# A state-space layer and an attention layer on one core: first stacks loaded beside the last scans, and another order within a scan step

## Chip, core and metric

One core of a Trainium2 chip runs the whole program. The metric is the device time of one execution in microseconds (us), here the median of three runs. PE is TensorE, DVE VectorE, ACT ScalarE, POOL GpSimd; SP is SyncE, whose queue issues all transfers.

## What is computed

x has 4 batches of 1024 tokens of 128 values. Two blocks follow each other, each with layer norms ahead and behind and a residual: a selective state-space layer, and attention with a mixture of eight experts. Cut to what the change touches:

```
x1 = x  + layernorm(ssm(layernorm(x)))
x2 = x1 + layernorm(ffn(layernorm(x1)))
ssm:  xx, res = split(x @ in_w.T);  xx = silu(conv(xx) + conv_b)
      dt, B, C = split(xx @ xproj_w.T);  delta = softplus(dt @ dt_w.T + dt_b)
      for t: state = exp(delta*A) * state + delta*B*xx;  y = sum_n(C * state)     # 16 states n per channel
      out = ((y + xx*D) * silu(res)) @ out_w.T
ffn:  h = x + softmax(q k / sqrt(8)) v @ wo.T      # 16 heads of 8, on rmsnorm(x)
      out = h + sum over the two chosen of 8 experts
```

## The kernel before

The 256 channels of the first layer are two halves of 128 partitions. For each of 4 batches, half and state there is one **step**: 32 steps a batch, 128 in all. In step j PE broadcasts a row of B into `psB` (L487) and one of C into `psC` (L493); DVE multiplies `psB` by `du` (L780) and runs the scan over 1024 tokens (L785) with the decay `dA` that ACT made (L635, three slots); ACT copies C to `cbc` (L643); POOL multiplies the state by it (L397); PE adds the 16 states of a half into `psY` (L501). PE broadcasts one step ahead, ACT makes decays two ahead, PE's sums lag two.

All else of that layer is laid between the steps by hand, at pair numbers n = 0 to 15 (after steps 2n and 2n+1). `PRODUCTS` says what PE makes at which n and ACT empties a pair later: turn, conv, gate, rows and delta of the next batch, and out, rturn, q, k and v of the batch before. DVE's share is in `other_work` (L724): `gated` (L715: add from `psY`, then multiply by the gate) at n = 8 and 0; `centre` (a sum at L707, a centring at L708) at `norm_x`, `NORM_Y`, `NORM_F` and `mean_square` (L713) one n later, with ACT's square (L614) between them; the split of the rows of B and C into bf16 parts at `SPLIT` (L757 to L760, with two casts); the last operation of `delta` (L766) at n = 13 and 14. POOL adds roots, multiplies and residuals (L345 to L379).

q and k leave as three bf16 parts each (ACT L575, L576, L620; POOL L384, L387), stored to `scratch` by SP (L320); batch 2's middle and lowest parts come behind the last scan, with v of batch 2 between the last sums of states. Batch 3's norms, q, k and v are made in the attention block, and its parts there (POOL L965, L969).

The attention block works on 16 **quads** of four heads. For each, 18 transfers (L899) fill `q_stack` and `k_stack` (four slots; rows 64 to 127 are cleared first). 64 **pieces** (PE L1021, reduced by DVE at L1191) give row maxima; their parts go as a **shift** into three rows of `q_stack` (L905); then 16 units of scores (L1037), exponentials (L1143) and values (L1047), with the pieces of later quads between (20 pieces ahead). In the first quad there is nothing to overlap: DVE clears slot 0 (L1233, L1234), does nine of the fourteen steps of the last norm (L1158 to L1179), then the 64 pieces with the other five, then 20 pieces of quad 1. SP's order there: stacks 0, v, stacks 1, the six stores of batch 3's parts, shift 0, stacks 2 and 3, the expert weights (L920), then shift i and stacks i + 3 in turn. Blocks end when every engine and the last awaited transfer are done.

## Time and profile before

| | us |
|---|---|
| runs | 1894.87 median of 3 (1891.70 to 1899.12) |
| profiled execution | 1891.12, its span 1889.3 |
| scans, first to last | 56.9 to 625.1 |
| attention block, first instruction | 657.15 |
| first scores | 742.98 |
| experts begin | 1536.1 |
| PE / DVE / ACT / POOL busy | 1694 / 1458 / 1035 / 480 |

```profile
PE   5798798898878458999999999999999879999997
...
DVE  2979998998999387888888888888885335555555
ACT  3768577767756203666666666666667522222221
POOL 2756666866777434000000000000000100000000
PEclk9898998998998757999999999999999969999999
```

Each digit is the busy share, in tenths, of one of 40 equal slices of 47.2 us (9: 90% or more; PEclk: the granted clock of TensorE in tenths of its full speed). Busy shares tell which engine a stage leans on; what a change is worth is read from the waits of that stage. A timeline row is start, length, engine, line, operation, output <- inputs, shapes, count, and in brackets the idle time ahead of it with what ended it. Rows merged under a count are given from the first start.

### The profile page before, as it was taken

The page shows a single profiled execution, that of the slowest core. Times are in us where ns is not written, and L with a number is a line of the kernel's source. Part 1 is how long each engine was busy: PE and PEld are TensorE (multiplying, and loading weights), DVE is VectorE, ACT ScalarE, POOL GpSimd, SP SyncE. Part 2 cuts the span into 40 slices and gives each one's busy share as a digit, 9 for nine tenths or more (in the row PEclk, how much of TensorE's full clock was granted, in tenths as well). Part 3 has the DMA queues.
Part 4 walks back from the last instruction along what each step waited for, and adds up shares of the span by engine and source line. Part 5 has one row for each costly group of instructions (what it writes and reads, how often), then busy time and mean ns, then how long its engine had stood idle before and what let it go on. Part 6 is the DMA issues. An engine that isn't in the chain of part 4 may idle for free. (4 is left out here: it accounts for less than half of the span.)

```text
span 1889.3 us, 20341 instructions
## 1 busy us (share of the span) xinstructions
PE 1694.4 (90%) x7632; PEld 725.4 (38%) x7632; DVE 1458.1 (77%) x2014; ACT 1035.4 (55%) x1289; POOL 480.0 (25%) x273
## 2 busy tenths in 40 slices
PE   5798798898878458999999999999999879999997
PEld 2233333433333212333333333333332456666665
DVE  2979998998999387888888888888885335555555
ACT  3768577767756203666666666666667522222221
POOL 2756666866777434000000000000000100000000
PEclk9898998998998757999999999999999969999999
DMA  2000000000000132411111111111000000000000
GB/s 69 1 1 1 0 1 0 29 17 0 28 17 1 45 83 73 101 23 25 28 28 26 25 25 28 30 23 25 12 1 2 1 1 0 6 6 7 12 6 12
DMA packets 32361, 38.60 MB, mean 20 GB/s; under 512 B 7040, under 2 KB 19592, under 8 KB 32264
## 3 DMA queue, kind: packets, MB, share of 16 engines
q1 hardware_dynamic: 32264, 37.31, 9.1%
q8 instruction: 60, 0.98, 0.2%
q14 instruction: 37, 0.30, 0.1%
HBM read 26.94 MB, written 9.96 MB: 20 GB/s over the span
## 5 line engine op out<-in xcount | busy, mean ns | idle before, releaser
L1191 DVE TENSOR_REDUCE mpiece<-banks 128x1 f32<-128x512 f32 x1024 | 639.9, 683 | 92.8 <-PE banks L1021 89.7
L1143 ACT ACTIVATE probs<-psS 128x1024 f32<-128x1024 f32 x512 | 496.2, 1021 | 252.0 <-PE psS L1037 251.6
L1021 PE MATMUL banks<-k_stack,q_stack 96*128 96x512 bf16 x1024 | 366.1, 397 | 47.1 <-DMA k_stack<-scratch 37.0
L397 POOL TENSOR_TENSOR state<-state,cbc 128x1024 f32<-128x1024 f32 x128 | 308.9, 2419 | 165.7 <-DVE state L785 151.6
L1037 PE MATMUL psS<-q_stack,k_stack 128*128 128x512 bf16 x1024 | 305.6, 381 | 4.1 <-DMA q_stack<-m_parts 3.0
L785 DVE TENSOR_TENSOR_SCAN state<-dA,psB 128x1024 f32<-128x1024 f32 x128 | 292.7, 2287 | 4.4
L1047 PE MATMUL banks<-probs,vq 128*32 128x512 f32 x2048 | 273.3, 605 | 0.0
L501 PE MATMUL psY<-state,ident 128*128 128x512 f32 x512 | 261.5, 636 | 3.0 <-POOL state L397 2.0
L1487 ACT ACTIVATE gate<-psA 128x512 f32<-128x512 f32 x128 | 76.4, 597 | 255.5 <-PE psU L1459 255.5
L1021 PEld LDWEIGHTS banks<-k_stack,q_stack 96*128 96x128 bf16 x1024 | 81.7, 97 | 349.4 <-DVE mpiece L1191 247.0
L635 ACT ACTIVATE dA<-delta,a_neg 128x1024 f32<-128x1024 f32 x128 | 146.8, 1147 | 85.1 <-DVE state L785 84.8
L1524 DVE TENSOR_TENSOR hT<-gate,psU 128x512 f32<-128x512 f32 x128 | 88.0, 688 | 120.4 <-ACT gate L1487 120.4
L981 POOL COPY vq<-v_all 128x256 f32<-128x256 f32 x16 | 6.3, 400 | 666.9 <-PE banks L1047 666.9
L780 DVE TENSOR_TENSOR psB<-du,psB 128x1024 f32<-128x1024 f32 x128 | 155.3, 1213 | 22.8 <-PE psB L487 22.7
L643 ACT ACTIVATE cbc<-psC 128x512 f32<-128x512 f32 x256 | 140.3, 593 | 42.6 <-PE psC L493 37.7
L1037 PEld LDWEIGHTS psS<-q_stack,k_stack 128*128 128x128 bf16 x1024 | 98.4, 101 | 124.7 <-ACT probs L1143 20.0
L501 PEld LDWEIGHTS psY<-state,ident 128*128 128x128 f32 x512 | 105.3, 207 | 90.2 <-issue 73.7
L1459 PE MATMUL psA<-rT,w 128*128 128x512 f32 x256 | 133.9, 605 | 5.0 <-DVE hT L1524 4.2
L1469 PEld LDWEIGHTS psD<-w,hT 128*128 128x128 f32 x1024 | 124.2, 192 | 30.3 <-issue 30.3
L1459 PE MATMUL psU<-rT,w 128*128 128x512 f32 x256 | 132.8, 600 | 0.0
L487 PE MATMUL psB<-stack,sel 96*128 96x512 bf16 x256 | 82.4, 406 | 53.5 <-DVE state L785 48.6
L1469 PE MATMUL psD<-w,hT 128*128 128x128 f32 x1024 | 124.5, 275 | 0.0
(194 smaller groups left out, 1333.0 us busy)
## 6 DMA issues: line engine op xcount, KB each, us to landing
q_stack<-scratch SPq DMA_DIRECT2D x144, 64.0 KB
k_stack<-scratch SPq DMA_DIRECT2D x144, 64.0 KB
scratch<-parts SPq DMA_DIRECT2D x36, 128.0 KB
out<-xs SPq DMA_DIRECT2D x8, 256.0 KB, 2.3
scratch_v<-conv_w SPq DMA_DIRECT2D x6, 256.0 KB, 2.0
v_all<-scratch_v SPq DMA_DIRECT2D x3, 512.0 KB, 8.9
scratch<-probs SPq DMA_DIRECT2D x6, 256.0 KB
w<-in_w1T SPq DMA_DIRECT2D x1, 1024.0 KB, 11.5
```

The lines of the kernel that those rows point to most:

```text
L397: nc.gpsimd.tensor_tensor(state[:, j % STATES, :], state[:, j % STATES, :], cbc[:, j % CSLOTS, :], ALU.mult).then_inc(hc_ready, 1)
L501: last = nc.tensor.matmul(psY[:, half(c)], ident[:], state[:, j % STATES, half(c)], start=(j % NS == 0), stop=(j % NS == NS - 1))
L635: nc.scalar.activation(dA[:, j % SLOTS, :], delta[:, b % 2, h, :], ACT.Exp, scale=a_neg[:, h, n:n + 1]).then_inc(dA_ready, 1)
L780: nc.vector.tensor_tensor(psB[:, j % 2, :], du[:, b % 2, h, :], psB[:, j % 2, :], ALU.mult).then_inc(dBu_ready, 1)
L785: nc.vector.tensor_tensor_scan(state[:, j % STATES, :], dA[:, j % SLOTS, :], psB[:, j % 2, :], 0.0, ALU.mult, ALU.add).then_inc(scans, 1)
L1021: nc.tensor.matmul(next_slot(), q_stack[0:KM, s, h, q * P:(q + 1) * P], k_stack[0:KM, s, h, half * HB:(half + 1) * HB], start=True, stop=T ...
L1037: last = nc.tensor.matmul(psS[:, pair, g * HB:(g + 1) * HB], k_stack[:, s, h, kt * P:(kt + 1) * P], q_stack[:, s, h, half * HB:(half + 1) ...
L1047: last = nc.tensor.matmul(psO[32 * g:32 * g + 32, :], vq[:, i % 2, kt, g, :], probs[:, u % 2, pair, (g % 2) * HB:(g % 2 + 1) * HB], start= ...
L1143: nc.scalar.activation(probs[:, u % 2, pair, :], psS[:, pair, :], ACT.Exp, scale=SCALE).then_inc(exp_done, 1)
L1191: nc.vector.reduce_max(mpiece[:, i % 2, n:n + 1], next_slot(), AX).then_inc(slot_emptied, 1)
L1459: last = nc.tensor.matmul(dst[:, i, :], w[:, e, i * P:(i + 1) * P], rT_blocks[:, blk, :], start=True, stop=True)
L1469: last = nc.tensor.matmul(psD[:, g % 2, q, :], hT[:, g % 2, i, q * P:(q + 1) * P], w2[:, g % E, i, :], start=(i == 0), stop=(i == NI - 1))
```

## The change

Five things change; arithmetic is the same but for the order of a few norm operations.

1. `early` is room of [128, 2, 2, 1024] fp32 made outside both blocks. In the scans it is `delta[0]` and `du[0]` (even batches); it is also slot 0 of the ring of stacks. At n = 2 of the last batch POOL clears its rows (three memsets), and SP, behind the stores of batch 1's parts, issues quad 0's 18 transfers.
2. In the last batch rturn, q, k, v run at n = 10 to 13 in place of 12 to 15, the three norms of batch 2 one n earlier, and all parts of batch 2 within n = 13 to 15; nothing of them is left behind the scans. `norm_x` goes from n = 0 to 1.
3. A step of DVE is product, `beside_scan`, scan, `behind_scan`. Beside: the norms' sums (the sum of squares at step 2n + 3 ahead of that scan, where it was behind it). Behind: centring, add, gating one step after the add, the split in three steps with one cast of 64 rows in place of two of 32, `delta`. ACT's and POOL's places in a step stay.
4. In the attention block DVE begins with one mean and the pieces; POOL centres, multiplies and adds, ACT squares, DVE keeps the sums (at pieces 7, 29, 40, the second mean at 21). Turn, q, k and v move from pieces 32 to 50 to pieces 52 to 69, the 20 pieces of quad 1 following in the same loop.
5. Batch 3's parts live in `attn` and `sqr`; their middle parts are made by ACT after units 3 and 4 of quad 0. SP's order: v, stacks 1, shift 0, stacks 2, the six stores, stacks 3, the expert weights.

```diff
--- before.py
+++ after.py
...
+def load_stack_pair(sp, scratch, i, pair, stack_in):
...
+    for t, stack in enumerate(pair):
+        for x in range(3):
+            for y in range(3):
+                r = (x * 3 + y) * HD
+                src = scratch[i, t, x if t == 0 else y].rearrange("(h d) t -> d h t", d=HD)
+                sp.dma_start(stack[r:r + HD], src).then_inc(stack_in, 16)
...
+def early_stacks(early):
+    return [early[:, t].bitcast(BF16).rearrange("p h (g t) -> p (h g) t", t=L) for t in range(2)]
...
+        delta = [early[:, 0], sb("delta", [P, NH2, L])]
+        du = [early[:, 1], sb("du", [P, NH2, L])]
...
+        LAST_PRODUCTS = {
+            0: PRODUCTS[0],
+            2: PRODUCTS[2],
+            10: (("rturn", 0), ("rturn", 1)),
+            11: PRODUCTS[13],
+            12: PRODUCTS[14],
+            13: PRODUCTS[15],
+        }
...
-        RTURN, QS, KS = 12, 13, 14
...
-        GATE, NORM_Y, NORM_F, NORM_R, SPLIT, DELTA = (8, 0), 4, 7, 9, 11, (13, 14)
+        DELTA = (13, 14)
         SUBTRACT = {14: (0, 0), 15: (0, 1), 0: (1, 2), 1: (1, 3)}
         MIDDLE = {15: (0, 0), 0: (1, 1), 1: (1, 2), 2: (1, 3)}
         LOWEST = {0: (1, 0), 1: (1, 1), 3: (1, 2), 4: (1, 3)}
...
+        ADD_1, GATE_1, ADD_0, GATE_0 = 1, 2, 17, 18
...
+            return 3 if b == B - 1 else 4
...
+            return 6 if b == B - 1 else 7
...
+            return 8 if b == B - 1 else 9
...
+        SPLIT, DELTA_AT = (23, 24, 25), (27, 29)
...
+            return 10 if b < 0 else 1
...
+            return 2 * norm_x(b) + 1
...
+            return 2 * norm_x(b) + 1
...
+            return 2 * norm_x(b) + 3
...
+        LAST_SUBTRACT = {13: (0, 1), 14: (2, 3)}
+        LAST_MIDDLE = {13: (0, 1), 14: (2, 3)}
+        LAST_LOWEST = {14: (0, 1), 15: (2, 3)}
...
+                    if b == B - 3:
+                        sp.wait_ge(early_set, 3)
+                        sp.wait_ge(parts_stored, 16 * 3 * 2 * NB)
+                        load_stack_pair(sp, io["scratch"], 0, early_stacks(early), stack_in)
+                sp.wait_ge(stack_in, STACKED)
...
+                    if b == B - 1 and n == EARLY:
+                        pool.wait_ge(scans, b * STEPS)
...
+                        nc.gpsimd.memset(qs[64:KX].bitcast(F32), 0.0).then_inc(early_set, 1)
...
+                        nc.gpsimd.memset(ks[64:KM].bitcast(F32), 0.0).then_inc(early_set, 1)
...
+                        nc.gpsimd.memset(ks[KM:KX].bitcast(F32), ONES).then_inc(early_set, 1)
...
-                for n in range(3):
-                    middle_parts(n, B)
...
+                def mean(src):
...
+                    begin_norm()
+                    nc.vector.reduce_sum(ssum[:], src, AX).then_inc(mean_ready, 1)
...
+                def centre(src, k):
...
+                    dve.wait_ge(mean_ready, k)
                     nc.vector.scalar_tensor_tensor(out=cen[:], in0=bc(ssum, QT), scalar=-1.0 / DIM, in1=src,
                                                    op0=ALU.mult, op1=ALU.add).then_inc(cen_ready, 1)
...
-                def other_work(n, b, before, after):
...
-                    if 0 <= b < B and n == GATE[0]:
-                        gated(b, 0)
-                    if before and n == GATE[1]:
-                        gated(prev, 1)
...
+                def beside_scan(s, b, before, after):
...
+                    if later < B and s == X_MEAN(b):
...
+                        mean(xs[:, later * QT:(later + 1) * QT, :])
...
+                    if before and s == 2 * norm_f(b) + 1:
+                        dve.wait_ge(x1_ready, prev + 1)
+                        mean(xs[:, prev * QT:(prev + 1) * QT, :])
...
+                    if later < B and s == X_SQUARE(b) or before and s - 3 in (2 * norm_y(b), 2 * norm_f(b), 2 * norm_r(b)):
                         mean_square()
...
+                def behind_scan(s, b, before, after):
...
+                    if later < B and s == X_CENTRE(b):
+                        centre(xs[:, later * QT:(later + 1) * QT, :], means)
+                    if before and s == 2 * norm_y(b) + 1:
+                        centre(osb, means)
...
+                    if 0 <= b < B and s == ADD_0:
+                        add_du(b, 0)
+                    if before and s == ADD_1:
+                        add_du(prev, 1)
+                    if 0 <= b < B and s == GATE_0:
+                        gate(b, 0)
+                    if before and s == GATE_1:
+                        gate(prev, 1)
...
+                        if s == SPLIT[0]:
...
-                            st = stack[:, nxt % 2, :]
-                            ch.chain(nc.vector.tensor_tensor(rows, rows, st, ALU.subtract))
-                            for r in (32, 64):
-                                ch.chain(nc.vector.tensor_copy(st[r:r + 32, :], rows[r:r + 32, :]))
-                            nc.vector.tensor_tensor(st[64:96, :], rows[64:96, :], st[64:96, :], ALU.subtract).then_inc(stack_ready, 1)
...
+                            nc.vector.tensor_tensor(rows[BOTH_ROWS], rows[BOTH_ROWS], st[BOTH_ROWS], ALU.subtract).then_inc(rows_ready, 1)
+                        if s == SPLIT[1]:
...
+                            nc.vector.tensor_copy(st[BOTH_ROWS], rows[BOTH_ROWS]).then_inc(rows_ready, 1)
+                        if s == SPLIT[2]:
...
+                            nc.vector.tensor_tensor(st[LOWEST_ROWS], rows[LOWEST_ROWS], st[LOWEST_ROWS], ALU.subtract).then_inc(stack_ready, 1)
+                        if s in DELTA_AT:
...
                 for b in range(B):
-                    for n in range(NS):
...
+                    for step in range(STEPS):
...
+                        dve.wait_ge(bB_done, j + 1)
+                        nc.vector.tensor_tensor(psB[:, j % 2, :], du[b % 2][:, h, :], psB[:, j % 2, :], ALU.mult).then_inc(dBu_ready, 1)
+                        beside_scan(step, b, b >= 1, b + 1 < B)
+                        dve.wait_ge(dBu_ready, j + 1)
+                        dve.wait_ge(dA_ready, j + 1)
+                        if j >= STATES:
+                            dve.wait_ge(y_done, j - STATES + 1)
+                        nc.vector.tensor_tensor_scan(state[:, j % STATES, :], dA[:, j % SLOTS, :], psB[:, j % 2, :],
+                                                     0.0, ALU.mult, ALU.add).then_inc(scans, 1)
+                        behind_scan(step, b, b >= 1, b + 1 < B)
+                add_du(B - 1, 1)
+                gate(B - 1, 1)
...
+        homes = [attn[:, 2], attn[:, 3], sqr[:]]
+        parts = [home.rearrange("p q d -> p (q d)").bitcast(BF16)[:, c * L:(c + 1) * L] for home in homes for c in range(2)]
...
+        stacks = [early_stacks(early)] + [(q_stack[:, i], k_stack[:, i]) for i in range(RING - 1)]
...
-        NORMS_FIRST = 9
-        NORMS_AT = {8: (9,), 16: (10, 11), 20: (12,), 28: (13,)}
-        TURN_AT, Q_AT, K_AT, V_AT = 32, 38, 44, 50
+        SQUARES_AT = (7, 29, 40)
+        MEAN_AT = 21
+        TURN_AT, Q_AT, K_AT, V_AT = 52, 57, 63, 69
...
-                    if i:
...
+                        sp.wait_ge(ring_set, i * SET)
+                    load_stack_pair(sp, scratch, i, stacks[i % RING], stack_in)
...
-                load_stacks(0)
...
                 load_stacks(1)
+                load_shift(0)
+                load_stacks(2)
                 for t in range(2):
                     sp.wait_ge(parts_ready, t + 1)
                     for x in range(3):
-                        sp.dma_start(scratch[LASTB * PER:, t, x], parts[t][:, x, :]).then_inc(parts_stored, 16)
-                load_shift(0)
-                for i in range(2, RING):
-                    load_stacks(i)
+                        sp.dma_start(scratch[LASTB * PER:, t, x], part(t, x)).then_inc(parts_stored, 16)
+                load_stacks(3)
                 for dst, src in expert_loads:
                     sp.dma_start(dst, src).then_inc(expert_load, 16)
                 for i in range(NQUAD - RING):
                     load_shift(i + 1)
                     sp.wait_ge(pv_done, (i + 1) * NB)
+                    if i + RING == LASTB * PER:
+                        sp.wait_ge(parts_stored, STORED)
                     load_stacks(i + RING)
                 for i in range(NQUAD - RING + 1, NQUAD):
                     load_shift(i)
...
+                def clear_q(i):
...
+                    nc.gpsimd.memset(stacks[i][0][64:KX].bitcast(F32), 0.0).then_inc(ring_set, 1)
...
+                def clear_k(i):
...
+                    nc.gpsimd.memset(stacks[i][1][64:KM].bitcast(F32), 0.0).then_inc(ring_set, 1)
...
+                    nc.gpsimd.memset(stacks[i][1][KM:KX].bitcast(F32), ONES).then_inc(ring_set, 1)
...
+                def centre(k, src):
+                    pool.wait_ge(mean_ready, k)
+                    nc.gpsimd.tensor_tensor(cen[:], src, bc(ssum, QT), ALU.subtract).then_inc(cen_ready, 1)
...
-                set_slot(0)
+                centre(1, fb)
+                pool.wait_ge(cen_ready, 1)
+                clear_q(1)
                 root(1)
-                set_slot(1)
+                nc.gpsimd.tensor_tensor(cen[:], cen[:], bc(rstd, QT), ALU.mult).then_inc(normed, 1)
+                pool.wait_ge(normed, 1)
+                nc.gpsimd.tensor_tensor(xb, cen[:], xb, ALU.add).then_inc(normed, 1)
+                pool.wait_ge(normed, 2)
+                centre(2, xb)
+                pool.wait_ge(cen_ready, 2)
+                clear_k(1)
                 root(2)
+                nc.gpsimd.tensor_tensor(fb, cen[:], bc(rstd, QT), ALU.mult).then_inc(normed, 1)
+                pool.wait_ge(normed, 3)
                 nc.gpsimd.memset(vq[:], 0.0).then_inc(const, 1)
                 pool.wait_ge(const, 1)
+                root(3)
+                nc.gpsimd.tensor_tensor(xn[:], fb, bc(rstd, QT), ALU.mult).then_inc(r_ready, 1)
...
                                             base=-32 * g, pattern=[[-1, HD + 1]], channel_multiplier=1).then_inc(const, 1)
                 pool.wait_ge(const, CONST)
-                root(3)
...
+                vq_of(0)
+                vq_of(1)
+                pool.wait_ge(vq_ready, 2)
+                clear_q(2)
+                clear_k(2)
+                for t in range(2):
+                    pool.wait_ge(part1_ready, 2 * t + 2)
+                    nc.gpsimd.tensor_tensor(rest[t], rest[t], part(t, 0), ALU.subtract).then_inc(rest_ready, 1)
+                    pool.wait_ge(rest_ready, t + 1)
+                for t in range(2):
+                    pool.wait_ge(part2_ready, t + 1)
+                    nc.gpsimd.tensor_tensor(part(t, 2), rest[t], part(t, 1), ALU.subtract).then_inc(parts_ready, 1)
+                    pool.wait_ge(parts_ready, t + 1)
+                clear_q(3)
+                clear_k(3)
+                for i in range(2, NQUAD):
+                    vq_of(i)
...
                 pe.wait_ge(stack_in, STACKED)
-                for n in range(NMAX):
+                for n in range(NMAX + LEAD * PACE):
+                    if n == NMAX:
+                        maxima_out(0)
+                        pe.wait_ge(stack_in, 2 * STACKED)
...
                     if n == Q_AT:
...
                     if n == V_AT:
                         v_rows()
-                    piece(0, n)
-                maxima_out(0)
+                    piece(n // NMAX, n % NMAX)
                 pe.wait_ge(const, CONST)
-                pe.wait_ge(stack_in, 2 * STACKED)
-                for n in range(LEAD * PACE):
-                    piece(1, n)
...
+                def square(k, src):
+                    act.wait_ge(cen_ready if k < 3 else normed, k)
+                    nc.scalar.activation(sqr[:], src, ACT.Square).then_inc(squared, 1)
...
+                square(1, cen[:])
+                square(2, cen[:])
+                square(3, fb)
...
-                for t in range(2):
...
-                    nc.scalar.activation(parts[t][:, 1, :], rest[t], ACT.Copy).then_inc(part2_ready, 1)
-                act.wait_ge(parts_stored, STORED)
...
+                        if i == 0 and u in (3, 4):
+                            middle_part(u - 3)
...
+                def mean(k, src):
+                    if k == 2:
+                        dve.wait_ge(normed, 2)
+                    nc.vector.reduce_sum(ssum[:], src, AX).then_inc(means, 1)
+                    dve.wait_ge(means, k)
+                    nc.vector.tensor_scalar(ssum[:], ssum[:], 1.0 / DIM, None, ALU.mult).then_inc(mean_ready, 1)
...
+                def mean_square(k):
+                    dve.wait_ge(squared, k)
+                    nc.vector.reduce_sum(ssum2[:], sqr[:], AX).then_inc(var_ready, 1)
...
+                    if i == 0 and half == 0:
+                        dve.wait_ge(parts_ready, 2)
+                    if i == 2 * PER and half == 0:
+                        dve.wait_ge(parts_stored, STORED)
...
-                nc.vector.memset(q_stack[64:KX, 0].bitcast(F32), 0.0).then_inc(set_v, 1)
-                nc.vector.memset(k_stack[64:KM, 0].bitcast(F32), 0.0).then_inc(set_v, 1)
-                for k in range(NORMS_FIRST):
-                    norm_step(k)
+                mean(1, fb)
                 for n in range(NMAX):
-                    for k in NORMS_AT.get(n, ()):
-                        norm_step(k)
+                    if n == MEAN_AT:
+                        mean(2, xb)
+                    if n in SQUARES_AT:
+                        mean_square(SQUARES_AT.index(n) + 1)
                     pieces(0, n, n + 1)
                 row_maxima(0)
                 maxima_parts(0)
```

## Rows read from the trace of the kernel before

**Rows 1.** Timeline of VectorE in the last scans; columns: start us, us, instruction.
```profile
618.11 1.21 DVE L780 TENSOR_TENSOR psB<-du,psB 128x1024 f32<-128x1024 f32 x1
621.56 1.21 DVE L780 TENSOR_TENSOR psB<-du,psB 128x1024 f32<-128x1024 f32 x1
```
**Rows 2.** Groups by line, VectorE, 66 to 626 us: busy us, mean ns | idle before.
```profile
L780 DVE TENSOR_TENSOR psB<-du,psB 128x1024 f32<-128x1024 f32 x126 | 152.9, 1213 | 22.8 <-PE psB L487 22.7
L713 DVE TENSOR_REDUCE ssum<-sqr 128x8 f32<-128x1024 f32 x11 | 13.4, 1217 | 4.8 <-ACT sqr L614 4.7
L708 DVE SCALAR_TENSOR_TENSOR cen<-ssum,xs 128x1024 f32<-128x1024 f32 x5 | 13.1, 2613 | 0.2
L722 DVE TENSOR_TENSOR sres<-xx,sres 128x1024 f32<-128x1024 f32 x7 | 12.2, 1748 | 0.2
L759 DVE CAST stack<-soft 32x1024 bf16<-32x1024 f32 x6 | 10.2, 1703 | 0.2
...
L708 DVE SCALAR_TENSOR_TENSOR cen<-ssum,conv_w 128x1024 f32<-128x1024 f32 x3 | 7.3, 2440 | 0.1
```
**Rows 3.** Timeline of all engines from the last scan to the attention block.
```profile
625.24 2.35 POOL L397 TENSOR_TENSOR state<-state,cbc 128x1024 f32<-128x1024 f32 x1 [1.09 <-DVE state L785]
...
627.67 3.60 PE L501 MATMUL psY<-state,ident 128*128 128x512 f32 x8
...
631.30 1.28 DVE L719 SCALAR_TENSOR_TENSOR xx<-xx,d_vec,psY 128x1024 f32<-128x1024 f32 x1 [6.21 <-PE psY L501]
...
639.46 0.60 ACT L583 ACTIVATE xf<-psC 128x512 f32<-128x512 f32 x1 [2.28 <-PE psC L472]
...
640.66 3.37 POOL L387 TENSOR_TENSOR parts<-soft,parts 128x512 bf16<-128x512 f32 x3 [9.73 <-ACT parts L620]
641.84 8.36 SPq L320 DMA_DIRECT2D scratch<-parts  x9
657.15 1.80 POOL L940 MEMSET k_stack<- 32x2048 f32 x1 [13.12 <-POOLq L300]
```
**Rows 4.** Timeline of the attention block's start.
```profile
676.40 6.25 PE L1021 MATMUL banks<-k_stack,q_stack 96*128 96x512 bf16 x11 [36.98 <-DMA k_stack<-scratch]
...
729.10 12.03 DVE L1191 TENSOR_REDUCE mpiece<-banks 128x1 f32<-128x512 f32 x20
...
742.98 1.89 PE L1037 MATMUL psS<-q_stack,k_stack 128*128 128x512 bf16 x4 [2.98 <-DMA q_stack<-m_parts]
```
**Rows 5.** Timeline of the last batch around the norm of y (steps 9 to 11).
```profile
533.56 2.35 POOL L397 TENSOR_TENSOR state<-state,cbc 128x1024 f32<-128x1024 f32 x1 [1.08 <-DVE state L785]
...
534.56 2.44 DVE L708 SCALAR_TENSOR_TENSOR cen<-ssum,conv_w 128x1024 f32<-128x1024 f32 x1
...
541.62 2.29 DVE L785 TENSOR_TENSOR_SCAN state<-dA,psB 128x1024 f32<-128x1024 f32 x1
...
543.04 1.06 ACT L614 ACTIVATE sqr<-cen 128x1024 f32<-128x1024 f32 x1
...
544.14 1.22 DVE L713 TENSOR_REDUCE ssum<-sqr 128x8 f32<-128x1024 f32 x1 [0.23 <-ACT sqr L614]
```
**Rows 6.** Timeline: VectorE ahead of the scans, and a delta behind a scan.
```profile
47.96 1.40 DVE L759 CAST stack<-soft 32x1024 bf16<-32x1024 f32 x2
...
328.90 1.20 DVE L766 TENSOR_TENSOR delta<-delta,soft 128x1024 f32<-128x1024 f32 x1
329.12 3.20 POOL L397 TENSOR_TENSOR state<-state,cbc 128x1024 f32<-128x1024 f32 x1 [3.90 <-DVE state L785]
```
**Rows 7.** Timeline of SP's queue and PE in quad 0, and expert loads: landing us.
```profile
756.76 7.38 SPq L920 DMA_DIRECT2D w<-in_w2T  x1
...
783.74 2.04 SPq L905 DMA_DIRECT2D q_stack<-m_parts  x3
...
790.27 0.60 PE L1037 MATMUL psS<-q_stack,k_stack 128*128 128x512 bf16 x2
...
DMA to landing us min/median/max: 2.3/11.5/16.5
```

247 lines of the change are left out of this document (109 added, 138 removed).

## Prediction, made before the result was known

> **What bounds the kernel now.** Four stages follow each other and no two overlap, so each is read by itself: the slices of the page first, then the busy time by stretch. The attention loop (743 to 1490 us) and the experts (to 1889) run with PE at 100%; the change leaves their loops alone. What it touches lies ahead: the scans (57 to 625 us), where VectorE (DVE) is busy for 8 or 9 tenths of nearly every slice, and the hand-over from there to the first scores at 742.98, where nothing is.
>
> In the scans a bare step, one product with B and one scan, starts every 621.56 - 618.11 = 3.45 us [rows 1], and 128 steps make 442 of the 568 us. The rest is DVE's other work and its waits, by the groups of instructions [rows 2]: 22.7 us for PE's broadcast of B, only 4.7 us for ScalarE's (ACT's) squares, and some operations that are much dearer than they need be. Centring from x or xf took 13.1 us for 5 and from conv_w 7.3 us for 3; the gating 12.2 for 7; the cast 10.2 for 6. An operation of DVE on a tile of this size costs 1.22 us where nothing is in its way (the sum of squares, 13.4 for 11).
>
> The hand-over is a chain [rows 3]. The last scan ends 625.1; GpSimd (POOL) multiplies by C to 627.6; PE sums the last states behind the v product, to 631.3; DVE adds and gates; PE projects and ACT empties, at 640.06; then the middle and lowest parts of batch 2 and nine stores, whose issue ends 650.2; the block ends and attention starts at 657.15. From there [rows 4] the first piece of the row maxima waits for quad 0's stacks until 676.40, while DVE clears rows and does nine steps of the last norm. The scores start at 742.98. So from the attention block's start to the first scores it is 85.8 us.
>
> **The change: end of the scan block.** Batch 2's rturn, q, k and v move to steps 21, 23, 25 and 27 of the last batch, and its parts to steps 26 to 31, so ACT's emptying at 640.06 is what ends the block [rows 3]. That removes 657.15 - 640.06 = 17.1 less about 0.8 us of block end. v no longer sits ahead of the last sums: they go 1.8 us earlier if POOL is on time. It isn't quite. Its multiply takes 2.35 us (625.24 to 627.6), so it has 1.1 us spare a step, and now gets 8 subtractions of 1.12 us (x3 in 3.37 [rows 3]) in six steps: 9.0 against 6.6 spare, and the order of them leaves the last multiply about 2.7 us late by my count. I take 0.9 us later for the output: block end at 641.8, that is 15.4 us saved; the ends are 18.2 (POOL on time) and 14. ACT and PE carry the moved products as they do in the earlier batches.
>
> **Early stacks.** Quad 0's rows go into delta[0] and du[0], read last by the scans of batch 2. POOL clears them in step 4 of the last batch: 3 memsets of 1.80 us, the size of the one at 657.15 [rows 3], 5.4 us less 1.1 spare. Its multiply for step 4 then ends 6.7 us after its scan. PE needs it by three steps (10.35) less its own sum (1.8, half of 3.60 [rows 3]) and the broadcast, so by about 8 us, or the broadcast of B four steps on is late. So 0, and up to 3 us if the parts in the steps before it add up. The 18 DMAs run beside scans on an idle queue: SP has only batch 1's parts ahead of them and batch 2's behind, and the latter come 18 steps later.
>
> **Start of attention.** With the stacks there, DVE starts pieces 1.4 us after the block's start (one reduction and a small scaling). The run of reductions is 0.601 us a piece (12.03 for 20 [rows 4]), paced by DVE. From PE's first piece (676.40) to the end of the 84th reduction (729.10 + 12.03) it is 64.7 us, of which 0.7 lie ahead of the first reduction; the change takes three DVE operations of 1.22 us out of it (two multiplies and a square) and adds one mean (1.4): 61.7. The chains on POOL and ACT (up to 2.4 us an operation of this size on POOL, 1.06 on ACT [rows 5]) end ahead of pieces 7, 21, 29 and 40, where DVE asks for them, and of the turn at 52. Quad 1's stacks start after POOL's clears, about 23 us in, and are wanted at piece 64, 47 us in: hidden. PE's wait for the shift, 2.98 us [rows 4], goes, as SP sends it ahead of stacks and stores. Sum: 1.4 + 61.7 = 63.1 us in place of 85.8: 22.7 saved; ends 20 and 24, for stalls of PE's own products that move.
>
> **The new order of a step: what it gives.** Means and squares' sums (one SBUF input) now stand between product and scan, and operations with two SBUF inputs, or a cast, directly behind a scan. Why that matters is seen at one norm [rows 5]: POOL starts its multiply at 533.56, the centring comes at 534.56, and takes until POOL is done: 2.44 us. Where DVE's operation stands directly behind the scan it is first: delta at 328.90 took 1.20, and POOL's multiply 3.20 in place of 2.35 [rows 6]. So behind a scan each costs 1.2: centring 20.4 - 8 x 1.22 = 10.6 us less; gating, by then alone behind its scan, 12.2 - 7 x 1.23 = 3.6 less; one cast a batch in place of two, 10.2 - 3 x 0.7 = 8.1 less (0.70 each for the two ahead of the scans [rows 6]). 22.3 us in all; I take 20, as POOL runs late behind a norm and may hold the scan's end there; the ends are 12 and 24, in which stretches bound by PE take some. Before the first scan one cast less is 0.7 us.
>
> The Trainium skill, page SBUF — State Buffer, section "SBUF: two separate sides", says that VectorE and GpSimd share a port pair as an exclusive lock, given to whichever instruction starts first and held to its end. By that rule all of the 22.3 is to be had wherever POOL is idle at the scan's end, and the trace agrees with 2.44 against 1.20.
>
> **What it costs.** The sum of squares is moved ahead of the scan of its step, but ACT's square is not moved. At that norm [rows 5] the scan before ends 540.4, ACT then makes a decay and two copies of C and squares from 543.04 to 544.1; DVE hid all of this behind the scan of 541.62 and waited 0.23. Now it comes to the sum at 541.6, waits 2.5 us, and only then scans. ACT can't be earlier: its decay needs the slot of the scan that ended at 540.4, and decay, copies and square take the 3.7 us from there. The next product starts a whole scan later, 2.2 us (541.62 to 543.8). There are 11 such sums in the scans (2 for x, 9 for the three norms of three batches); in three of them the gating lay between scan and sum too and hid up to 0.9 us more, some of it a wait of its own: 11 x 2.2 + 3 x 0.3 = 25 us. Ends: 12, if ACT runs ahead half of the time or if PE's lateness of 22.7 us [rows 2] would have taken those 2.2 anyway; 30. The scans thus come out at -0.7 - 20 + 25 = about +4.
>
> **A new wait in the first quad.** The stacks of quad 3 and the expert weights now go after the parts of batch 3, and ACT makes the middle ones after unit 4 of quad 0. A quad takes some 47.3 us (742.98 to 790.27 [rows 4, 7]), a unit 3, so they are ready about 18 us behind the first scores. Before, the last weights (w2) began to issue 13.8 us behind the scores (756.76) and landed 16.5 us later [rows 7]. Now SP has ahead of them the wait to 18, six stores (5.6 by the nine [rows 3]) and 18 loads of a third of a us: w2 begins at about 32 and lands at 48.7. The shift of quad 1, issued at 40.8 (783.74), queues behind it and lands at about 49.5; PE wants it at 47.3 (790.27). Stall 2.2 us; ends 0 and 5. That small transfers wait behind large ones is seen at 742.98, where the shift issued behind the six stores was late.
>
> The Trainium skill, page DMA: Bandwidth & Descriptors, section "Queues, rings and completion order", says that each DMA engine takes the descriptors of a ring in order; this speaks against putting 3 MB ahead of a shift, and by it the 2.2 us stand; were the rings free of each other the term would be 0.
>
> **Sum**, against the profiled execution (span 1889.3, 1891.1 with what lies around it): 1891.1 - 15.4 - 22.7 + 4 + 2.2 = 1859.2. The median of the runs, 1894.9, is 3.8 above that execution, which lies by the lowest of the three; I keep 1859.
>
> **Rivals.** (1) The squares cost nothing, as ACT or the other stalls make room: the scans gain 21 in place of losing 4, 1834. Against it stand the 3.7 us of ACT's work that follow a scan's end [rows 5]. 0.12. (2) The order gains nothing at the port, or POOL, pushed back by DVE each time, makes PE's sums and broadcasts late: the memsets bring POOL to 6.7 us and 8 is the limit, and the three norms of a batch put their roots and multiplies on it too; scans +15 to +20, 1872. 0.13. (3) Slower: POOL's lateness passes the 8 us in each of the 11 norms and in the last steps, and from then each late microsecond is DVE's. To lose the 38 saved it needs more than 38 / 11 = 3.5 us a norm beyond the 2.2; nothing but the memsets adds so much. 0.02. (4) The early load isn't early: SP held by batch 1's parts or the clears, or the maxima of the first quad bound by something new, so that half of the 22.7 stays: 1870. 0.08.
>
> **How the numbers follow.** The forecast's own range, from the ends above, is 1848 to 1868, with 0.65. The range given takes in rivals 2 and 4, and part of rival 1: 1842 to 1873. 0.5% of 1894.9 is 9.5 us, about what a measurement here tells from no change: faster needs under 1885.4. All cases but the third and a tail of the second and fourth are: 0.96 faster, 0.02 same, 0.02 slower.
>
> **What would show it.** Right: the wait for k_stack at the start of attention gone and the last stores of the scan block ahead of its last scan; centring, gating and casts at 1.2, 1.2 and 0.7 us; DVE's wait for squares risen from 4.7 to about 28 us; a PE wait for the shift of quad 1. Wrong: squares waits under 12 us, centring still at 2.4, waits for B above 35 us, or a first score later than 63 us after the block's start.

## The result, and the profile after

The changed kernel takes 1883.4 us (median of 6 runs, 1879.0 to 1886.4), the kernel before 1894.9 beside it (median of 5, 1887.0 to 1899.1; a sixth run, of 9343 us, is left out); the ratio is 0.9946, 95% interval 0.9922 to 0.9971. So it is faster, by 10 to 12 us and not by the 32 to 36 of the forecast, and lies outside the range (1842 to 1873). Its profiled execution spans 1877.2 us against 1889.3. By stage:

| stage | before, us | after, us | difference | forecast |
|---|---|---|---|---|
| start to the first scan | 58.1 | 56.5 | -1.6 | -0.7 |
| first scan to last scan (starts) | 564.7 | 587.9 | +23.2 | +5 |
| last scan to attention block | 34.4 | 15.5 | -18.8 | -15.4 |
| attention block to first scores | 85.8 | 63.7 | -22.2 | -22.7 |
| first scores to the end | 1146.3 | 1153.6 | +7.3 | +2.2 |

The hand-over came as forecast, a little better; the scans and the first quad gave nearly three quarters of it back.

**The scans.** Groups by line on VectorE (DVE), 66 to 648 us, of the changed kernel (busy us, mean ns | idle before it and what ended it), to be held against [rows 2]:

```profile
L904 DVE TENSOR_TENSOR psB<-du,psB 128x1024 f32<-128x1024 f32 x64 | 77.7, 1214 | 9.0 <-PE psB L581 9.0
L904 DVE TENSOR_TENSOR psB<-early,psB 128x1024 f32<-128x1024 f32 x61 | 74.3, 1218 | 26.9 <-PE psB L581 26.9
L812 DVE TENSOR_REDUCE ssum<-sqr 128x8 f32<-128x1024 f32 x11 | 13.4, 1220 | 31.6 <-ACT sqr L708 31.6
L824 DVE TENSOR_TENSOR sres<-xx,sres 128x1024 f32<-128x1024 f32 x7 | 11.8, 1686 | 0.0
...
L807 DVE SCALAR_TENSOR_TENSOR cen<-ssum,xs 128x1024 f32<-128x1024 f32 x5 | 7.8, 1565 | 0.0
L875 DVE TENSOR_TENSOR soft<-soft,stack 64x1024 f32<-64x1024 f32 x3 | 7.6, 2535 | 0.0
...
L807 DVE SCALAR_TENSOR_TENSOR cen<-ssum,conv_w 128x1024 f32<-128x1024 f32 x3 | 4.2, 1401 | 0.0
...
L878 DVE CAST stack<-soft 64x1024 bf16<-64x1024 f32 x3 | 2.0, 658 | 0.0
```

Centring fell from 20.4 to 12.0 us and the cast from 10.2 to 2.0. The gating stayed where it was (12.2 to 11.8), though 1.2 each had been named, and the first subtraction of the split rose from 1.2 to 2.5 us each. The wait for the squares rose from 4.7 to 31.6 us, near the 28 named beforehand; the wait for B rose from 22.7 to 35.9 (9.0 and 26.9), and "above 35" had been named as the sign that the reading was wrong.

**The hand-over.** Timeline of all engines of the changed kernel around the end of the scans, beside [rows 3]:

```profile
643.19 1.21 DVE L904 TENSOR_TENSOR psB<-du,psB 128x1024 f32<-128x1024 f32 x1
...
644.43 2.29 DVE L910 TENSOR_TENSOR_SCAN state<-dA,psB 128x1024 f32<-128x1024 f32 x1
...
645.83 4.65 POOL L491 TENSOR_TENSOR state<-state,cbc 128x1024 f32<-128x1024 f32 x2
...
652.55 1.28 DVE L818 SCALAR_TENSOR_TENSOR xx<-xx,d_vec,psY 128x1024 f32<-128x1024 f32 x1 [5.83 <-PE psY L595]
...
659.09 0.60 ACT L677 ACTIVATE xf<-psC 128x512 f32<-128x512 f32 x1 [1.19 <-PE psC L566]
659.95 1.28 SPq L1033 DMA_DIRECT2D v_all<-scratch_v  x3
...
659.99 0.81 PE L1176 MATMUL banks<-early 96*128 96x512 bf16 x3 [0.94 <-PEq L378]
```

The last product is at 643.19 where it was at 621.56 [rows 1]. POOL's last multiply ends at 650.5, some 1.3 us behind what it would be on time, where 2.7 had been counted. The attention block starts 0.3 us after the last emptying, and PE has its first piece at once, with no wait for stacks. One sign named beforehand did not show: the last six stores of batch 2's parts are issued from 644.8 to 650.3, behind the start of the last scan and not ahead of it; they cost nothing, as the block runs to 659.69. The first scores come 63.7 us after the block's start; later than 63 had been named as a sign of being wrong, and it is so by 0.7. The first scores and the start of quad 1, timeline of PE, compare [rows 4, 7]:

```profile
723.61 1.91 PE L1192 MATMUL psS<-early 128*128 128x512 bf16 x4
...
776.71 1.03 PE L1192 MATMUL psS<-q_stack,k_stack 128*128 128x512 bf16 x2 [6.73 <-DMA q_stack<-m_parts]
```

And SP's queue in between:

```profile
737.55 3.34 SPq L1040 DMA_DIRECT2D scratch<-attn  x4
...
756.42 4.53 SPq L1043 DMA_DIRECT2D w<-in_w3T  x1
761.15 6.02 SPq L1043 DMA_DIRECT2D w<-in_w2T  x1
767.22 6.77 SPq L1029 DMA_DIRECT2D q_stack<-m_parts  x3
```

The stall of quad 1 is there, three times as long as forecast: w2 begins to issue 37.5 us behind the first scores (32 forecast), and the shift behind it needs 6.8 us to issue where it took 2.0 [rows 7].

### The profile page after: what moved, and what is told of

Same layout as the page of the kernel before. It is cut to its first block and busy times, and to the rows that moved or that the text cites. A ratio compares the mean times of both kernels' runs of the same rounds, so it can differ in the third digit from the quotient of the medians.

```text
span 1877.2 us, 20341 instructions
## 1 busy us (share of the span) xinstructions
PE 1702.4 (91%) x7632; PEld 726.9 (39%) x7632; DVE 1429.5 (76%) x1998; ACT 1038.1 (55%) x1292; POOL 507.7 (27%) x284
## 5 line engine op out<-in xcount | busy, mean ns | idle before, releaser
L491 POOL TENSOR_TENSOR state<-state,cbc 128x1024 f32<-128x1024 f32 x128 | 325.0, 2549 | 170.7 <-DVE state L910 160.1
L595 PE MATMUL psY<-state,ident 128*128 128x512 f32 x512 | 269.1, 652 | 6.9 <-POOL state L491 6.3
L1176 PE MATMUL banks<-k_stack,q_stack 96*128 96x512 bf16 x768 | 264.8, 384 | 5.4 <-DVE mpiece L1338 5.1
L1192 PE MATMUL psS<-q_stack,k_stack 128*128 128x512 bf16 x768 | 228.6, 381 | 7.4 <-DMA q_stack<-m_parts 6.7
L1176 PEld LDWEIGHTS banks<-k_stack,q_stack 96*128 96x128 bf16 x768 | 59.9, 96 | 223.5 <-DVE mpiece L1338 173.3
L587 PE MATMUL psC<-stack,sel 96*128 96x512 bf16 x256 | 92.3, 417 | 35.1 <-ACT stack L654 8.0
L1192 PEld LDWEIGHTS psS<-q_stack,k_stack 128*128 128x128 bf16 x768 | 73.0, 101 | 100.7 <-ACT probs L1304 19.7
L1176 PE MATMUL banks<-early 96*128 96x512 bf16 x256 | 99.4, 424 | 8.9 <-DVE mpiece L1338 7.9
```

The source lines that it names most:

```text
L491: nc.gpsimd.tensor_tensor(state[:, j % STATES, :], state[:, j % STATES, :], cbc[:, j % CSLOTS, :], ALU.mult).then_inc(hc_ready, 1)
L587: nc.tensor.matmul(bank, sel[:, NS + n, :], stack[:, b % 2, half(c)], start=True, stop=True).then_inc(bC_done, 1)
L595: last = nc.tensor.matmul(psY[:, half(c)], ident[:], state[:, j % STATES, half(c)], start=(j % NS == 0), stop=(j % NS == NS - 1))
L1176: nc.tensor.matmul(next_slot(), stacks[s][0][0:KM, h, q * P:(q + 1) * P], stacks[s][1][0:KM, h, half * HB:(half + 1) * HB], start=True, st ...
L1192: last = nc.tensor.matmul(psS[:, pair, g * HB:(g + 1) * HB], stacks[s][1][:, h, kt * P:(kt + 1) * P], stacks[s][0][:, h, half * HB:(half + ...
```

## The experiments

In all of them the last scan's start is the reading for the scans. Before it is 622.80, after 644.43. From first to last scan e1, e5 and e9, whose scans are the same, take 550.3 to 553.1 us, so that differences under 3 us are told by no single profile. The first scan itself starts between 55.6 and 59.0 us in kernels with the same work ahead of it. What follows the first scores takes 1153.4 to 1154.0 us in every profile that has SP's order of the changed kernel, so there the medians of whole runs, too, tell what the scans take, to within the 3 us by which the hand-over varies (15.5 to 18.4 from the last scan to the attention block).

**e1: the sum of the squares behind its scan.** All else of the change is kept.

```
 def beside_scan(s, b, before, after):
...
-    if later < B and s == X_SQUARE(b) or before and s - 3 in (...):
-        mean_square()
 def behind_scan(s, b, before, after):
...
+    if later < B and s == X_SQUARE(b) or before and s - 3 in (...):
+        mean_square()
```

> The changed kernel with one line moved: the sum of the squares stands behind the scan of the same step again, not between its product and its scan. Theory A (the sum ahead of its scan is what costs, as ScalarE makes the square only after a decay and two pairs of copies of C): DVE's waits for the squares in the scans fall from 31.6 us to about 5, the steps that hold a sum from 6.6 to 9.2 us to about 4.8, and the last scan starts 24 to 30 us before 644.43, so at about 617; total about 1853. Theory B (what was saved at the port is taken by PE's late broadcast of B, and would be whatever the sum does): the waits for B rise from 36 us to 50 or more, the last scan starts at 630 or later, total 1865 or more.

1845.6 us, ratio 0.9745 (0.973 to 0.976). The last scan in the timeline of e1:

```profile
608.08 2.29 DVE L910 TENSOR_TENSOR_SCAN state<-dA,psB 128x1024 f32<-128x1024 f32 x1
```

Groups of e1 (DVE, 66 to 616 us):

```profile
L904 DVE TENSOR_TENSOR psB<-du,psB 128x1024 f32<-128x1024 f32 x64 | 77.8, 1215 | 8.8 <-PE psB L581 8.7
L904 DVE TENSOR_TENSOR psB<-early,psB 128x1024 f32<-128x1024 f32 x61 | 74.2, 1217 | 22.1 <-PE psB L581 22.1
L812 DVE TENSOR_REDUCE ssum<-sqr 128x8 f32<-128x1024 f32 x11 | 13.3, 1210 | 3.8 <-ACT sqr L708 3.8
L824 DVE TENSOR_TENSOR sres<-xx,sres 128x1024 f32<-128x1024 f32 x7 | 9.4, 1341 | 0.0
...
L875 DVE TENSOR_TENSOR soft<-soft,stack 64x1024 f32<-64x1024 f32 x3 | 4.8, 1613 | 0.0
```

One line moved, and the last scan starts 36.4 us earlier, well over the 24 to 30 expected. The waits for the squares are 27.8 us of it. The rest is what these had pushed about: the waits for B fall by 5.1, gating and subtraction by 5.2 (against that, the adds wait 3.0 us more for `psY`). In the changed kernel both met a multiply of POOL that was late; the dearest gating, timeline of all engines:

```profile
288.63 1.90 POOL L457 TENSOR_TENSOR xf<-cen,rstd 128x1024 f32<-128x1024 f32 x1
288.71 2.90 DVE L824 TENSOR_TENSOR sres<-xx,sres 128x1024 f32<-128x1024 f32 x1
```

Theory A stands, B falls.

**e2: the square early in ScalarE's queue, the sum still ahead of the scan.**

```
 if j + 2 < B * STEPS:
     decay(j + 2)
+if step % 2 == 0:
+    squares_at(n, b)
...
-squares_at(n, b)
 middle_parts(n, b)
```

> The changed kernel, the sum left ahead of its scan, but ScalarE's square put directly behind the first decay of its pair of steps instead of behind both steps' decays and copies. Theory A (the square's place in ScalarE's queue is the whole cost): waits for the squares under 5 us, last scan at about 617, total about 1853, as with the sum moved back. Theory C (a sum ahead of the scan costs by itself, as it delays POOL's multiply and PE behind it): the waits for the squares go but waits for B grow by 10 us or more, last scan at 627 or later. Theory B: last scan at 630 or later.

1850.6 us, ratio 0.9775 (0.976 to 0.979); last scan at 616.01. Groups of e2 (DVE, 66 to 622 us):

```profile
L905 DVE TENSOR_TENSOR psB<-early,psB 128x1024 f32<-128x1024 f32 x61 | 74.2, 1217 | 28.4 <-PE psB L581 28.2
L813 DVE TENSOR_REDUCE ssum<-sqr 128x8 f32<-128x1024 f32 x11 | 13.3, 1210 | 0.0
```

The wait is gone altogether, and 28.4 of the 36.4 us come back (30.8 of 36.7 counted from the first scan); so the square's place in ScalarE's queue is the larger part. Another 5 to 8 us go with the sum's own place (5.0 by the medians, 5.9 from the first scan, 7.9 by the last scan's start): the waits for B are 38.0 us here and 30.8 in e1. Theory C had asked for 10 us more of them and 627 or later; that did not come.

**e6: the kernel before with only the sum ahead of the scan.**

```
-if later < B and n == norm_x(b) + 1 or before and n in (NORM_Y + 1, ...):
+if b < 0 and n == norm_x(b) + 1:
     mean_square()
...
     ... psB[:, j % 2, :], ALU.mult).then_inc(dBu_ready, 1)
+    if step % 2 and (b + 2 < B and n == norm_x(b) + 1 or b >= 1 and n in (NORM_Y + 1, ...)):
+        mean_square()
     dve.wait_ge(dBu_ready, j + 1)
```

> The kernel before with one thing moved: the sum of the squares stands between the product and the scan of the last step of its pair, where it stood behind that scan. Theory A1 (the 2.2 us a norm that the prediction read from the old order are right for that order, and the changed kernel's 3.3 come from its interplay): waits for the squares rise from 4.7 to about 28 us, the last scan starts 24 to 28 us later, at 647 to 651, total about 1917. Theory A2 (the reading of 2.2 was itself too small, what is pushed back on POOL and PE costs in any order): last scan at 655 or later, total 1925 or more.

1925.5 us, ratio 1.0167 (1.0142 to 1.0193). The last scan starts at 656.76. Groups of e6 (DVE, 66 to 660 us):

```profile
L780 DVE TENSOR_TENSOR psB<-du,psB 128x1024 f32<-128x1024 f32 x126 | 152.8, 1213 | 30.3 <-PE psB L487 30.2
...
L713 DVE TENSOR_REDUCE ssum<-sqr 128x8 f32<-128x1024 f32 x11 | 13.4, 1220 | 33.9 <-ACT sqr L614 33.9
```

The last scan is 34.0 us later in the old order too, so A2: the price read from the trace of before was too small, and the new order did not make it. (By whole runs it is 31.6 us, 26.9 to 36.5 by the interval, which alone would not shut out A1's 28; the wait of 33.9 and the last scan do.) Which norms cost it is told by DVE's wait at each of the eleven sums, first in the changed kernel, then in e6:

| steps of | norm x | y | f | r |
|---|---|---|---|---|
| batch 0 | 2.0, 2.6 | | | |
| batch 1 | 3.1, 2.5 | 3.9, 2.4 | 4.0, 4.0 | 2.9, 4.4 |
| batch 2 | | 3.9, 2.4 | 4.0, 3.8 | 2.9, 3.9 |
| batch 3 | | 2.0, 2.6 | 2.0, 2.0 | 0.9, 3.3 |

Counted by the scans' starts, from the scan ahead of a batch's sum for y to the scan ahead of the next sum behind its r, the three norms of batches 1, 2 and 3 cost 10.0, 12.8 and 7.2 us in the changed kernel against e1, and 9.3, 12.9 and 5.7 in e6 against before. So batch 3, in which the prediction read its norm [rows 5], comes to about 2 us a norm, as it said, and batches 1 and 2 to 3 or 4. In the old order y is cheap in every batch; in the changed kernel y of batch 1 waits twice as long as y of batch 3 (timelines of ScalarE and of DVE):

```profile
245.30 0.69 ACT L645 ACTIVATE xx<-psC,conv_b 128x512 f32<-128x512 f32 x1 [2.75 <-PE psC L531]
...
250.95 1.22 DVE L812 TENSOR_REDUCE ssum<-sqr 128x8 f32<-128x1024 f32 x1 [3.88 <-ACT sqr L708]
...
553.57 1.22 DVE L812 TENSOR_REDUCE ssum<-sqr 128x8 f32<-128x1024 f32 x1 [2.01 <-ACT sqr L708]
```

ScalarE works its list in order, and ahead of y's and f's squares in batch 1 stands the emptying of a convolution product of the next batch, for which it waits 2.75 us here and 3.19 at f; the copies of C, the decay and the square come behind it. At r of batch 1 it is something else, seen in the trace of the kernel before (ScalarE and DVE, timeline):

```profile
288.57 1.28 ACT L597 ACT_TABLE_LOAD   x1
...
291.89 1.28 ACT L600 ACT_TABLE_LOAD   x1
293.18 1.15 ACT L635 ACTIVATE dA<-delta,a_neg 128x1024 f32<-128x1024 f32 x1
...
297.19 1.07 ACT L614 ACTIVATE sqr<-xf 128x1024 f32<-128x1024 f32 x1
...
298.29 1.22 DVE L713 TENSOR_REDUCE ssum<-sqr 128x8 f32<-128x1024 f32 x1 [1.56 <-ACT sqr L614]
```

Two table loads and two Silus of the next batch hold ScalarE for 4.6 us; the decay comes late, the copies and the square behind it too, and the sum waits 1.6 us even behind its scan. The last batch has no next one, so a norm read there shows neither of the two.

**e3: all of DVE's other work in the order of before.** Early stacks, moved parts, clears and the single cast are kept; the norm of x is one n earlier again.

```
 for step in range(STEPS):
     ... product ...
-    beside_scan(step, b, b >= 1, b + 1 < B)
     ... scan ...
-    behind_scan(step, b, b >= 1, b + 1 < B)
+    if step % 2:
+        other_work(step // 2, b, b >= 1, b + 1 < B)
```

> The changed kernel with DVE's other work in the order of before: everything after the second scan of a pair, in lumps, the norm of x one pair earlier again. The early stacks, batch 2's moved parts, the clears, the split of the last norm and the one cast in place of two are kept. By the terms of the prediction (order +4 in the scans) the last scan would start at about 640; by the traces, which show the scans 21.6 us longer, it starts at 622 or a little before if the order is the whole of it, total about 1856. If the moved parts and clears cost something of their own, it stays at 626 or later.

1861.0 us, ratio 0.9833 (0.9814 to 0.9852). The last scan starts at 618.16. Groups of e3 (DVE, 66 to 620 us):

```profile
L913 DVE TENSOR_TENSOR psB<-du,psB 128x1024 f32<-128x1024 f32 x64 | 77.7, 1213 | 6.5 <-PE psB L581 6.4
L913 DVE TENSOR_TENSOR psB<-early,psB 128x1024 f32<-128x1024 f32 x62 | 75.3, 1214 | 18.6 <-PE psB L581 18.5
```

The last scan is 4.6 us ahead of before and 26.3 ahead of the changed kernel; by the medians e3 is 22.4 us under the changed kernel, where the scans had lost 23.2. So the order is the loss, and moved parts and clears cost the scans nothing that these runs can tell. Between e3 and e1 lies the new order without the sum: 10.1 us (11.3 from the first scan). That is its lower end, as the profiled run of e3 is the fastest of its four (1854.6); by the medians it is 15.4. In busy time of DVE it saved more, against before: centring 9.4, gating 2.8, cast 8.2 us, less 1.2 for the subtraction; but the waits for B are 30.8 us in e1 and 24.9 in e3.

**e7: centring put where POOL holds the port** (on top of e1: from behind its scan to between the next step's product and scan).

```
 def beside_scan(s, b, before, after):
...
+    if later < B and s - 1 == X_CENTRE(b):
+        centre(xs[:, later * QT:(later + 1) * QT, :], means)
...
 def behind_scan(s, b, before, after):
...
-    if later < B and s == X_CENTRE(b):
-        centre(xs[:, later * QT:(later + 1) * QT, :], means)
```

> The changed kernel with the sum behind its scan and, besides, the 8 centrings of the scans moved from behind a scan to between product and scan of the next step, where POOL's multiply is running. If the port is what made centring dear, each takes 2.3 us or more in place of 1.4 (11.0 us for 8 with the centring behind the scan), and the last scan starts 8 us or more after 608.08. If centring costs the same 1.2 to 1.4 there, the gains of the new order come from something else, and the last scan moves by under 3 us.

1847.9 us (two runs), ratio 0.9755 (0.9723 to 0.9786); last scan at 611.57. Groups of e7 (DVE, 66 to 615 us):

```profile
L807 DVE SCALAR_TENSOR_TENSOR cen<-ssum,xs 128x1024 f32<-128x1024 f32 x5 | 12.8, 2554 | 0.0
...
L807 DVE SCALAR_TENSOR_TENSOR cen<-ssum,conv_w 128x1024 f32<-128x1024 f32 x3 | 6.6, 2214 | 0.0
```

19.4 us for 8 in place of 11.0: 2.4 each, as where it met POOL's multiply before. That is what the Trainium skill, page SBUF — State Buffer, section "SBUF: two separate sides", says of the shared port, that whichever instruction starts first holds it to its end, and this trace agrees. But the 8.4 us of DVE's time move the last scan by only 3.5 (2 by the medians), little more than profiles of the same scans differ by, and the expectation of 8 missed. The port decides the cost of the operation, not what the operation costs the kernel.

**e10 and e11: does PE swallow the rest?** e1 and e3 with one of the convolution's four taps; the other three are left out. One run each.

```
-for t in range(KC):
-    last = nc.tensor.matmul(bank, tap_w[:, t, ...], ..., start=(t == 0), stop=(t == KC - 1))
+for t in range(KC - 1, KC):
+    last = nc.tensor.matmul(bank, tap_w[:, t, ...], ..., start=True, stop=True)
```

> The changed kernel with the sum behind its scan, and only the last of the convolution's four taps computed (three are left out, so PE has 2.8 us less per conv bank in the scans). To be read against the same cut with the old order. The new order saved some 19 us of VectorE's busy time, but only 10.1 us of the scans. If PE's late broadcasts, queued behind its products, swallow the rest, the waits for B fall from 30.8 to some 12 us here and the two kernels with one tap lie 15 us or more apart at the last scan. If they stay 10 us apart, something else takes it.

> The same cut (one tap of the convolution in place of four) with DVE's other work in the order of before. Waits for B fall from 25 to some 10 us, last scan at about 603; 15 us or more behind the new order with one tap if PE swallows the new order's gain, about 10 if not.

Last scans at 586.13 and 600.88, first scans at 46.58 and 45.72: the two lie 14.8 us apart, 15.6 from the first scan, where with four taps it is 10.1 and 11.3. Waits for B, groups of DVE in e10 (66 to 589 us):

```profile
L904 DVE TENSOR_TENSOR psB<-du,psB 128x1024 f32<-128x1024 f32 x64 | 77.7, 1214 | 6.1 <-PE psB L581 6.0
L904 DVE TENSOR_TENSOR psB<-early,psB 128x1024 f32<-128x1024 f32 x59 | 71.7, 1216 | 15.7 <-PE psB L581 15.6
```

and in e11 (66 to 604 us):

```profile
L913 DVE TENSOR_TENSOR psB<-du,psB 128x1024 f32<-128x1024 f32 x64 | 77.6, 1213 | 5.3 <-PE psB L581 5.2
L913 DVE TENSOR_TENSOR psB<-early,psB 128x1024 f32<-128x1024 f32 x59 | 71.5, 1213 | 11.6 <-PE psB L581 11.6
```

With one tap the two lie 4.3 to 4.7 us further apart than with four. That would be the part of the gain which the convolution's matmuls swallowed, but it is not shown: each distance is that of two single profiles, that of e3 is a fast one, and by whole runs e3 and e1 lie 15.4 us apart and e11 and e10 16.4. The waits for B fell by 9 and not by 19; the largest left in e10 are 4.7 us at step 16 of batch 0, 4.0 at its steps 26 to 28, and 2.7 at step 27 of batches 1 and 2, behind other products, and for these no run was made.

One more thing differs between these kernels. The clock granted to TensorE, mean from the first to the last scan (1 is its full speed, 0.5 the lower of its two levels), is 0.93 before, 0.92 in the changed kernel, 0.90 in e6, 0.96 in e1, 0.94 in e2 and e3, and with one tap 0.93 (e10) and 0.92 (e11). One matmul of a broadcast takes 0.38 us at full speed and 0.63 at the lower level, so some of each difference in the waits for B may be the clock's; no run here holds it fixed.

**e4: the shift of quad 1 ahead of the expert weights.**

```
+load_shift(1)
 for dst, src in expert_loads:
     sp.dma_start(dst, src).then_inc(expert_load, 16)
 for i in range(NQUAD - RING):
-    load_shift(i + 1)
+    if i:
+        load_shift(i + 1)
```

> The changed kernel with the shift of quad 1 sent ahead of the expert weights on SP. PE's wait for that shift (6.7 us) is gone, nothing else changes: total 6 to 7 us under the changed kernel, about 1871 for the profiled execution. If the weights' place is not its cause (the row maxima of quad 1 themselves late), the wait stays over 3 us.

1876.3 us, ratio 0.9908 (0.9888 to 0.9928), 7.1 under the changed kernel's median. Timeline of e4, SP's queue:

```profile
763.62 2.06 SPq L1029 DMA_DIRECT2D q_stack<-m_parts  x3
...
768.08 1.65 SPq L1044 DMA_DIRECT2D w<-in_w2T  x1
```

PE begins the scores of quad 1 at 770.15 with no wait.

The shift was ready to go at 763.6, 3.6 us before SP reached it, and takes 2.1 us to issue when nothing is ahead. The wait is gone. The Trainium skill, page DMA: Bandwidth & Descriptors, section "Queues, rings and completion order", says that each DMA engine takes a ring's descriptors in order, which speaks for a shift ahead of 3 MB of weights. The result agrees, 6.7 us against none, but does not show that this order is the cause, as the edit also moves the shift in SP's own order of issue. In the changed kernel one of the three transfers spends 5.5 us in its issue and lands 7.2 us after that began, where in e4 the slowest takes 2.2: most of the delay is ahead of the ring.

**e5: both edits, e1 and e4.**

> The changed kernel with the two single edits that each shortened it: the sum of the squares behind the scan, and the shift of quad 1 ahead of the expert weights. If they are independent, as they lie in different stages, the time is that of the first (1845.6) less the wait of the shift seen there (6.5 us): 1839. If PE meets another wait at quad 1, over 1843.

1835.8 us, ratio 0.9693 (0.9672 to 0.9714), with no wait for a shift. The best of the versions, 47.6 us under the changed kernel and 58 under the kernel before.

**e8: and the early square as well.**

> The two edits together and ScalarE's square directly behind the first decay of its pair. The waits for the squares that are left (3.8 us) go; if the earlier square delays ScalarE's copies of C and the emptying of PE's products, waits for B take them back. 1836 by the first, 1839 or more by the second.

1836.8 us, ratio 0.9692 (0.9667 to 0.9717): the same as e5. The wait for the squares is 0 and that for B 33.5 us, as in e5 (33.7); neither of the two expectations is told apart by a difference of this size.

**e9: e5 with quad 0's stacks loaded at the start of attention.**

```
 if b == B - 3:
     sp.wait_ge(early_set, 3)
     sp.wait_ge(parts_stored, 16 * 3 * 2 * NB)
-    load_stack_pair(sp, io["scratch"], 0, early_stacks(early), stack_in)
...
+load_stack_pair(sp, scratch, 0, stacks[0], stack_in)
 for b in range(B - 1):
     sp.dma_start(v_all[...], io["scratch_v"][b]).then_inc(v_in, 16)
```

> The kernel with both edits (sum behind the scan, shift ahead of the weights; 1835.8 us), but with quad 0's 18 loads issued at the start of the attention block and not during the last scans. The rows they go to are cleared in the scans as before. If the early load is worth the wait that stood at the start of attention (19.3 us from the block's start to the first piece before), the first scores come about 18 us later, total about 1854; if the split of the last norm over three engines is what shortened this stage, the time moves by under 6 us, as those steps fill the wait.

1853.5 us, ratio 0.9782 (0.9756 to 0.9809), 17.7 above e5. Timeline of PE in e9:

```profile
642.18 5.59 PE L1177 MATMUL banks<-early 96*128 96x512 bf16 x10 [18.14 <-DMA early<-scratch]
...
705.53 1.91 PE L1193 MATMUL psS<-early 128*128 128x512 bf16 x4
```

The wait of 18.1 us is the whole of the difference. That does not make it the early load's alone. In the kernel before VectorE was busy nearly as long as the stacks were on their way (timeline of DVE):

```profile
673.62 1.23 DVE L1163 TENSOR_TENSOR sqr<-cen 128x1024 f32<-128x1024 f32 x1
677.12 4.88 DVE L1191 TENSOR_REDUCE mpiece<-banks 128x1 f32<-128x512 f32 x8 [2.27 <-PE banks L1021]
```

It cleared rows and did its nine norm steps until 674.85, 17.7 us behind the block's start, and had only 2.3 us left to wait. Early stacks with the norm left where it was would have won those 2.3 us, and 3.9 for the two clears (657.64 to 661.57), some 6 us by my estimate; that version was not run. And with the norm split but the stacks late (e9), the first scores come 80.6 us after the block's start for 85.8, and 3.0 of these 5 us are the old wait for the shift. So neither is worth much without the other: most of the 22.2 us won at the start of attention is owed to both together.

## Why the prediction was wrong

The direction was right, and of the large terms the two of the hand-over. Term by term, the measured ones from the stages above and from e1:

| term | forecast | ends | measured |
|---|---|---|---|
| end of the scan block | -15.4 | -18.2 to -14 | -18.8 |
| start of attention | -22.7 | -24 to -20 | -22.2 |
| prologue | -0.7 | | -1.6 |
| order, without the sum | -20 | -24 to -12 | -13.4 |
| sum ahead of its scan | +25 | +12 to +30 | +36.7 |
| shift of quad 1 | +2.2 | 0 to +5 | +7.3 |

The measured terms make -12.0, the spans differ by 12.1. (For the order: e1's scans, first to last, take 551.2 us, before's 564.7; with e5 and e9, whose scans are the same, it is 11.5 to 14.4. For the sum: the changed kernel's 587.9 less e1's. The -1.6 of the prologue is within what the first scan's start varies by.)

- **End of the block.** The mechanism held. POOL was 1.3 us late and not 2.7, from DVE's add to the last emptying it took 7.1 us and not 8.8 (652.55 to 659.69, before 631.30 to 640.06), and the block's own end 0.3 and not 0.8. Of the 1.7 us between add and emptying 1.6 are luck: the output projection on PE took 5.44 us before, at a mean granted clock of 0.79, and 3.81 in the changed kernel, at 1.00; in e1, at 0.72, it takes 5.37 and the stretch from the last scan to the block 18.4 us in place of 15.5, which would make this term -16.0.
- **Early stacks, split norm.** The mechanism held: in the steps behind POOL's clears DVE waits at most 0.8 us for B, and it is 63.7 us to the first scores for 63.1.
- **What it costs: the step that failed most.** "11 x 2.2 + 3 x 0.3 = 25 us" took one norm, y of batch 3, for all eleven. For that batch the price was about right (7.2 us for its three norms in the changed kernel, 5.7 in e6). But the three of batch 1 cost 10.0 and 9.3, those of batch 2 12.8 and 12.9, as ScalarE there has the next batch's products or its Silus and table loads ahead of the square, and DVE waits 2.9 to 4.4 us where 2.5 had been read (y in the old order excepted). Each late scan also made POOL late, whose multiplies then met the next gating or subtraction, and PE's broadcast of B: 10.3 us more between them. Even the upper end, 30, was short.
- **The order's gain.** The operations got cheaper by very nearly the amount named (19.2 us busy against 20), but 13.4 came through. The waits for B grew meanwhile, from 22.7 to 30.8 us (e1): a gain on DVE just ahead of a step where the broadcast is late anyway turns into a longer wait. Whether PE's products, its clock or both make it late is open (e10, e11). The prediction saw such stretches, in its ends, and then took a value near the full one.
- **Shift of quad 1.** The mechanism was right and the size three times too small. The parts were ready sooner than counted (13.9 us behind the first scores for 18), but everything behind them on SP was slower to issue: six stores 8.4 us for 5.6, 18 stack loads 8.9 for 6, the weights ahead of w2 6.1 us where they took 2.2 before. That makes 37.5 for 32, and the shift's own issue of 6.8 us, where 0.8 had been allowed, makes the rest.
- **Rival 2** (PE made late by POOL pushed back), at 0.13 and 1872, came nearest. Its waits for B came; it was not either this or the squares, but both, and the two were not added.

## What to carry to other kernels

- A wait for another engine's result costs what that engine's queue makes it. Read it in every place where it will stand, and not only in the last batch, whose neighbours are missing; a wait that is small but there behind the scan (1.6 us at r) says that ahead of the scan it will be large (4.4 us there in e6).
- When a small operation is moved into a chain, ask separately whether its input is ready there: mean and centring gained from the new order, the sum of squares lost 36 us by it, and with it alone moved back the change is worth 48 us and not 12.
- Time taken off one engine counts in full only where that engine ends the wait; where two engines take turns at it, here 13.4 of 19.2 us came through (e1) and some 2 to 4 of 8.4 (e7).
- Two changes can be worth much together and little alone: with either the stacks or the norm steps left at the start of attention, the other takes nearly those 18 us (e9, and the rows of before beside it).
